# A recommendation tower on eight cores: loads in thirteen pieces behind the gathers, first-layer products one to a step, quotients spread earlier, and the kept part added on VectorE

## The diff under test

W comes in eight pieces instead of four and w1 in four instead of three, and each bulk load from the fourth table on (the last two tables, W, w1 and w2) waits in the sync queue until a further pair of gathers has landed. The turn of a gathered block moves: blocks 5, 6 and 9 are turned one step earlier, blocks 7 and 8 between `sum_pair` and `transform` of their step instead of behind `transform`. First-layer products stand mostly one to a step; `part` is kept at step 16 instead of 18, so the products (3, 0) and (3, 1) move to the end. There, VectorE adds `part` to the bank, where TensorE brought it in by products with the identity, and outputs 2 and 3 go first. In the look-ups the spread quotients get banks of their own order, and are spread one block ahead.

```diff
-W_PARTS = [range(0, 5), range(5, 15), range(15, 35), range(35, NG)]
-W1_PARTS = [range(0, 1), range(1, 3), range(3, 7)]
+W_PARTS = [range(0, 5), range(5, 15), range(15, 22), range(22, 29), range(29, 35), range(35, 42), range(42, 49), range(49, NG)]
+W1_PARTS = [range(0, 1), range(1, 3), range(3, 5), range(5, 7)]
...
+OUTPUTS = (2, 3, 0, 1)
...
-AFTER = (5, 6, 7, 8, 9)
-TURN_STEP = {n: FIRST[n] for n in range(HOT, BLOCKS)}
-TURNED_BEFORE = {step: n for n, step in TURN_STEP.items() if n not in AFTER}
+AFTER = (5, 6, 9)
+TURN_STEP = {n: FIRST[n] - (n in AFTER) for n in range(HOT, BLOCKS)}
+TURNED_BETWEEN = {step: n for n, step in TURN_STEP.items() if n not in AFTER}
...
-LAYER1_AT = {7: [(0, 0)], 9: [(0, 1)], 10: [(1, 0)], 12: [(1, 1)], 15: [(2, 0)], 16: [(2, 1)], 18: [(3, 0), (3, 1)],
-             19: [(0, 2), (0, 3)], 20: [(1, 2), (1, 3)], 21: [(2, 2), (2, 3)], 22: [(3, 2), (3, 3)],
+LAYER1_AT = {7: [(0, 0)], 8: [(0, 1)], 10: [(1, 0)], 12: [(1, 1)], 15: [(2, 0)], 16: [(2, 1)],
+             17: [(0, 2)], 18: [(0, 3)], 19: [(1, 2)], 20: [(1, 3)], 21: [(2, 2)], 22: [(2, 3), (3, 2)], 23: [(3, 3)],
              24: [(4, 2)], 25: [(4, 3)], 26: [(5, 2)], 27: [(5, 3)]}
-PART_STEP = 18
-LATE = range(4, 6)
+PART_STEP = 16
+
+LATE = [(3, 0), (3, 1), (4, 0)], [(4, 1), (5, 0), (5, 1)]
...
+        quotient_banks = [0, 4, 2, 2, 2]
...
+            def after_gathers(n):
+
+                sp.wait_ge(gathered[(n - 1) // ROWS_PER_BLOCK], ((n - 1) % ROWS_PER_BLOCK + 1) * FULL)
...
             load_hot(2)
+
+            after_gathers(2)
             load_hot(3)
+            after_gathers(4)
             load_hot(4)
+            after_gathers(6)
             load_w(0)
             sp.dma_start(ident[:, :], t_ident).then_inc(ident_in, FULL)
+            sp.dma_start(dense[:, :], t_dense).then_inc(dense_in, FULL)
+            after_gathers(8)
             load_w(1)
...
-            sp.wait_ge(gathered[0], ROWS_PER_BLOCK * FULL)
+            after_gathers(10)
             load_w(2)
+            after_gathers(12)
             load_w1(0)
-            sp.wait_ge(gathered[1], ROWS_PER_BLOCK * FULL)
+            after_gathers(14)
+            load_w(3)
...
+            after_gathers(28)
+            load_w1(3)
+            after_gathers(30)
             sp.dma_start(w2[:, :, :], t_w2.rearrange("(t p) h -> p t h", p=P)).then_inc(w2_in, FULL)
...
             def spread_quotients(b):
 
                 if b > 1:
-                    pe.wait_ge(masked, 2 * b - 2)
-                spread_ids(b, 0, [t_ps[:, look_up_banks[2 * b], :, :], t_ps[:, look_up_banks[2 * b + 1], :, :]], q_spread)
+                    pe.wait_ge(ways_kept, (1, 4, 5)[b - 2])
+                spread_ids(b, 0, [t_ps[:, quotient_banks[b], :, :], t_ps[:, quotient_banks[b] + 1, :, :]], q_spread)
...
             for step in range(STEPS):
-                if step in TURNED_BEFORE:
-                    turn(TURNED_BEFORE[step])
                 if step >= LAG:
                     sum_pair(step - LAG)
+                if step in TURNED_BETWEEN:
+                    turn(TURNED_BETWEEN[step])
                 transform(step)
...
             late = late_banks[0]
-            for m in range(2):
-                pe.matmul(late[:, m, :], ident[:, :], part[:, m, :], start=(m == 0), stop=False, skip_group_check=True)
-                for k in LATE:
-                    layer1(late, k, m)
+            for k, m in LATE[0]:
+                layer1(late, k, m, first=((k, m) == LATE[0][0]))
             sum_pair(STEPS - 1)
+            for k, m in LATE[1]:
+                layer1(late, k, m)
             pe.wait_ge(z_kept, ZT)
+            for m in OUTPUTS:
+                last = layer1(late_banks[m // 2], ZT - 1, m)
+                if m % 2:
+                    last.then_inc(mlp_ready, 1)
...
+            for m in OUTPUTS[2:4]:
+
+                act.wait_ge(part_added, m + 1)
+                nc.scalar.activation(h1[:, m, :], both[:, m, :], ACT.Relu, bias=b1[:, m:m + 1]).then_inc(mlp_kept, 1)
...
+            dve.wait_ge(part_kept, 1)
+            dve.wait_ge(mlp_ready, 2)
+            for m in range(2):
+                nc.vector.tensor_tensor(both[:, m, :], late_banks[0][:, m, :], part[:, m, :], ALU.add).then_inc(part_added, 1)
```

More of the change, by code:

```diff
@@ L107 @@
 assert len(TILE_AT) == ZT and len(set(TURN_STEP.values())) == GATHERED
-LAYER1_AT = {7: [(0, 0)], 9: [(0, 1)], 10: [(1, 0)], 12: [(1, 1)], 15: [(2, 0)], 16: [(2, 1)], 18: [(3, 0), (3, 1)],
-             19: [(0, 2), (0, 3)], 20: [(1, 2), (1, 3)], 21: [(2, 2), (2, 3)], 22: [(3, 2), (3, 3)],
+LAYER1_AT = {7: [(0, 0)], 8: [(0, 1)], 10: [(1, 0)], 12: [(1, 1)], 15: [(2, 0)], 16: [(2, 1)],
+             17: [(0, 2)], 18: [(0, 3)], 19: [(1, 2)], 20: [(1, 3)], 21: [(2, 2)], 22: [(2, 3), (3, 2)], 23: [(3, 3)],
              24: [(4, 2)], 25: [(4, 3)], 26: [(5, 2)], 27: [(5, 3)]}
-PART_STEP = 18
-LATE = range(4, 6)
+PART_STEP = 16
+LATE = [(3, 0), (3, 1), (4, 0)], [(4, 1), (5, 0), (5, 1)]
 for step, products in LAYER1_AT.items():
     assert all(TILE_STEP[k] <= step for k, m in products)
-for n, step in TURN_STEP.items():
-    assert n in AFTER
 STARTS = [min(q for q, pair in enumerate(PAIRS) if any(place_of(g) == (Z, 0) for g in pair)) + LAG for Z in range(1, ZT)]
@@ L149, in build_tower @@
         part = sb("part", [P, 2, ROWS])
+        both = sb("both", [P, 2, ROWS])
         y = sb("y", [1, ROWS])
@@ L222, in build_tower @@
         part_kept = sem("part_kept")
+        part_added = sem("part_added")
         mlp_ready = sem("mlp_ready")
@@ L251, in _ @@
             load_hot(2)
+            after_gathers(2)
             load_hot(3)
+            after_gathers(4)
             load_hot(4)
+            after_gathers(6)
             load_w(0)
             sp.dma_start(ident[:, :], t_ident).then_inc(ident_in, FULL)
+            sp.dma_start(dense[:, :], t_dense).then_inc(dense_in, FULL)
+            after_gathers(8)
             load_w(1)
-            sp.dma_start(dense[:, :], t_dense).then_inc(dense_in, FULL)
-            sp.wait_ge(gathered[0], ROWS_PER_BLOCK * FULL)
+            after_gathers(10)
             load_w(2)
+            after_gathers(12)
             load_w1(0)
-            sp.wait_ge(gathered[1], ROWS_PER_BLOCK * FULL)
-            load_w1(1)
-            load_w(3)
-            sp.wait_ge(gathered[2], ROWS_PER_BLOCK * FULL)
+            after_gathers(14)
+            load_w(3)
+            after_gathers(16)
+            load_w(4)
+            after_gathers(18)
+            load_w1(1)
+            after_gathers(20)
+            load_w(5)
+            after_gathers(22)
+            load_w(6)
+            after_gathers(24)
+            load_w(7)
+            after_gathers(26)
             load_w1(2)
+            after_gathers(28)
+            load_w1(3)
+            after_gathers(30)
             sp.dma_start(w2[:, :, :], t_w2.rearrange("(t p) h -> p t h", p=P)).then_inc(w2_in, FULL)
@@ L310, in spread_ways @@
                     if b > 1:
-                        pe.wait_ge(ways_kept, (1, 4, 5)[b - 2])
+                        pe.wait_ge(quotients_kept, b + 1)
                     spread_ids(b, 1, [t_ps[:, 2, :, :], t_ps[:, 3, :, :]], way_spread)
@@ L318, in look_up @@
                 pe.wait_ge(one_hot_built, k + 1)
+                if k > 3:
+                    pe.wait_ge(masked, k - 3)
                 out = t_ps[:, look_up_banks[k], f % 2, :]
@@ L392, in layer1_step @@
                     for c, part_tiles in enumerate(W1_PARTS):
-                        if k == part_tiles[0] and m == 0:
+                        if k == part_tiles[0] and m == (2 if k >= LATE[0][0][0] else 0):
                             pe.wait_ge(w1_in[c], FULL)
@@ L407, in _ @@
             spread_quotients(0)
+            spread_quotients(1)
             spread_ways(0)
-            spread_quotients(1)
             spread_ways(1)
-            for f in range(4):
-                look_up(f)
+            look_up(0)
+            look_up(1)
+            spread_quotients(2)
+            look_up(2)
+            look_up(3)
             spread_ways(2)
-            pe.wait_ge(picks_in, FULL)
             look_up(4)
             look_up(5)
+            pe.wait_ge(picks_in, FULL)
             turn(0)
-            spread_quotients(2)
+            spread_quotients(3)
             look_up(6)
@@ L423, in _ @@
             look_up(9)
-            spread_quotients(3)
+            turn(1)
+            spread_quotients(4)
             look_up(10)
             look_up(11)
-            turn(1)
             spread_ways(4)
[L429 to L433, removed]
+            for f in range(12, 16):
+                look_up(f)
             turn(2)
-            for f in range(16, 20):
-                look_up(f)
+            look_up(16)
+            look_up(17)
             turn(3)
+            look_up(18)
+            look_up(19)
             turn(4)
@@ L452, in _ @@
             late = late_banks[0]
-            for m in range(2):
```

(70 more changed lines are left out.)

## What the kernel has to compute

```python
e = jnp.stack([tbl_0[ids[:, 0]], ..., tbl_39[ids[:, 39]]], axis=1)   # 2048 x 40 x 32
iidx, jidx = jnp.triu_indices(40, k=1)
z = jnp.einsum('bpd,pde,bpe->bp', e[:, iidx, :], bilinear_matrices, e[:, jidx, :])  # 2048 x 780
h = jnp.concatenate([z, dense_ctx], axis=1)          # 2048 x 796
h = jnp.maximum(h @ W_top1 + b_top1, 0.0)            # 512 wide
h = jnp.maximum(h @ W_top2 + b_top2, 0.0)            # 256 wide
y = h @ W_top3
```

## The kernel as it stood

| | before |
|---|---|
| time, median of 3 runs | 137.52 us (137.35 to 138.11) |
| time of the profiled execution | 138.92 us |
| its span on the slowest core (core 4) | 137.1 us |
| spans of all cores | 129.8 to 137.1 us |
| TensorE busy | 117.5 us (86%) |
| VectorE busy | 86.3 us (63%) |
| ScalarE busy | 25.1 us (18%) |
| GpSimd busy | 40.3 us (29%) |
| 27 to 37 us: TensorE, VectorE busy | 8.06, 7.02 us |
| 90 to 93 us: mean granted clock of TensorE | 0.63 of full |

### Profiler output for the unedited kernel

One profiled execution on the slowest core, in us unless ns is written; L12 is line 12 of the kernel. 1 busy time (PEld: TensorE's weight loads), 2 busy tenths in 40 slices (PEclk: granted clock), 3 DMA queues, 4 the chain that ended last, 5 costly groups with the idle time before them and its releaser, 6 DMA issues.

```text
span 137.1 us, 2721 instructions; the slowest of 8 cores (129.8 to 137.1 us)
## 1 busy us (share of the span) xinstructions
PE 117.5 (86%) x1170; PEld 73.8 (54%) x1170; DVE 86.3 (63%) x99; ACT 25.1 (18%) x39; POOL 40.3 (29%) x44
## 2 busy tenths in 40 slices
PE   6999996987748877989889599649999989999894
PEld 5877685767325433645444354336555555557580
DVE  2152979898258798858676589625197749884000
ACT  3564853560200000020011100102001010000242
POOL 2403119453055505053425052445534200000000
PEclk9999999999999999999999999975799999999999
DMA  3899950006700007700025800000000000000000
GB/s 35 271 281 302 328 174 5 5 10 200 275 7 7 10 10 243 302 13 2 8 14 170 298 5 10 10 10 10 14 0 10 10 5 0 0 5 0 0 0 0
DMA packets 4880, 10.48 MB, mean 76 GB/s; under 512 B 1373, under 2 KB 2822, under 8 KB 4614
## 3 DMA queue, kind: packets, MB, share of 16 engines
q1 hardware_dynamic: 3396, 9.64, 21.6%
q0 software_dynamic: 1280, 0.66, 3.2%
q10 hardware_dynamic: 194, 0.03, 0.1%
HBM read 10.32 MB, written 0.00 MB: 75 GB/s over the span
## 4 chain that ended last, share of the span: by engine, by line
DMA 47%; PE 30%; POOL 13%; issue 7%; DVE 1%; ACT 1%
DMA E<-in_tbl,idx 46%; POOL E L284 13%; PE z_ps L381 8%; PE t_ps L367 7%; PE x_ps L387 7%; PE t_ps L468 3%; PE t_ps L387 2%; PE z_ps L347 1%; DMA idx<-in_ids 1%; DVE prod L606 1%; PE z_ps L473 1%; PE t_ps L454 1%; ACT z L485 0%; ACT X L481 0%; ACT y L549 0%
## 5 line engine op out<-in xcount | busy, mean ns | idle before, releaser
L606 DVE TENSOR_TENSOR prod<-t_ps,X 128x1024 f32<-128x1024 f32 x45 | 53.4, 1221 | 24.8 <-issue 12.2
L284 POOL DMA_INDIRECT E<-in_tbl,idx x40 | 40.1, 1003 | 66.7 <-DMA E<-in_tbl,idx 58.2
L367 PE MATMUL t_ps<-X,W 32*128 32x256 f32 x420 | 31.8, 404 | 8.3 <-DVE prod L606 6.5
L381 PE MATMUL z_ps<-prod,picks 128*32 128x256 f32 x420 | 30.3, 393 | 2.4 <-ACT X L481 2.3
L367 PEld LDWEIGHTS t_ps<-X,W 32*128 32x128 f32 x420 | 20.2, 186 | 21.6 <-issue 12.2
L381 PEld LDWEIGHTS z_ps<-prod,picks 128*32 128x32 f32 x420 | 11.9, 110 | 16.2 <-issue 9.7
L387 PE MATMUL x_ps<-z,w 128*128 128x256 f32 x44 | 14.5, 435 | 0.0
L560 DVE TENSOR_SCALAR one_hot<-quotients,cols 128x512 fp32r<-128x512 f32 x26 | 11.4, 492 | 3.9 <-ACT quotients L504 3.8
L328 PE MATMUL t_ps<-one_hot,heads 128*128 128x256 f32 x36 | 9.4, 296 | 2.6 <-issue 1.6
L577 DVE SCALAR_TENSOR_TENSOR picked<-ways,cols,t_ps 128x512 f32<-128x512 f16 x10 | 7.4, 744 | 5.8 <-PE t_ps L322 4.0
L481 ACT ACTIVATE X<-z_ps 128x256 f32<-128x256 f32 x5 | 1.9, 384 | 48.6 <-PE z_ps L347 48.6
(11 more groups left out here) (40 smaller groups left out, 58.1 us busy)
## 6 DMA issues: line engine op xcount, KB each, us to landing
W<-in_w SPq DMA_DIRECT2D x2, 1280.0 KB, 7.5
prod<-in_hot SPq DMA_DIRECT2D x3, 768.0 KB, 10.4
hot<-in_hot SPq DMA_DIRECT2D x2, 512.0 KB, 6.8
w<-in_w SPq DMA_DIRECT2D x2, 512.0 KB, 5.2
w<-in_w SPq DMA_DIRECT2D x1, 1024.0 KB, 5.4
E<-in_tbl,idx POOLq DMA_INDIRECT x40
W<-in_w SPq DMA_DIRECT2D x1, 640.0 KB, 13.9
W<-in_w SPq DMA_DIRECT2D x1, 320.0 KB, 12.7
```

The source lines that it names most:

```text
L284: pool.indirect_dma_start(out=E[:, e, bt, s * EMB:(s + 1) * EMB], out_offset=None, in_=tables[f], in_offset=bass.IndirectOffsetOnAxis(ap=i ...
L367: last = pe.matmul(t_ps[:, bank_of(q, a), h, :], W[rows, g, :], X[rows, GROUPS[g][1], :], start=True, stop=True)
L381: last = pe.matmul(z_ps[a * EMB:(a + 1) * EMB, 0, :], pick[:, EMB - PER - PER * k:2 * EMB - PER - PER * k], prod[:, q % PROD_RING, a, h, : ...
L606: nc.vector.tensor_tensor(product[:, 2 * part:2 * part + 2, :, :], t_ps[:, slot:slot + 2, :, :], target, ALU.mult).then_inc(multiplied, 1)
```

## Forecast, written ahead of the run

Three clocks side by side: gathers, look-ups, then TensorE and VectorE steps; the slowest core's chain ran through gathers to 92.3 us. 137.5 - 1.9 - 2 - 2.3 - 3 - 1.3 - 1 = 126.0, set at 126.5 us for other cores' waits, range 123.0 to 131.5.

## Measured

Change in run time: -4.5%.

The changed kernel takes 133.14 us (median of 10 runs, 130.57 to 133.83), the kernel before 137.98 us beside it (10 runs, 136.96 to 139.94). The ratio is 0.955, with a 95% interval of 0.949 to 0.962, so it is 4 to 5% faster; 126.5 us with at most 131.5 us was forecast. The ratio is taken over undisturbed runs alone and the medians over all runs, and the profiles of the kernels with the old loads and with the products of zeros come from disturbed runs, so that only waits and the clock of single stretches are read from them. The profiled execution took 132.33 us; its slowest core is now core 6, with a span of 130.5 us (core 4 with 137.1 us before).

A forecast was written before the change was run, and what follows sets the result against it.

The forecast's parts named there:

- the 1.9 + 2 us of the forecast: TensorE's one wait for the gather chain, 1.9 us, and the low clock behind it, about 2 us, should both go.
- all the rest: Terms beside the gathers and their clock: copies 2.3 us, waits for VectorE 3, products bringing back the kept part 1.3, look-ups 1.
- Copies of the turned blocks: In the 28 steps, turning blocks earlier or between a step's halves hides TensorE's 2.3 us of waits for copies.
- Waits for VectorE: In the 28 steps, moved turns and single first-layer products remove an estimated 3 of TensorE's 6.5 us of waits.
- The tail: At the end, adding the kept part on VectorE removes the products that bring it back, about 1.3 us.
- The look-ups: In the look-ups until about 37 us, quotients spread ahead fill part of TensorE's idle time: 1 us, an estimate.
- the low clock behind the gather wait: Fourteen products behind that wait took 1.93 us against 1.06 later; about 2 us over that stretch should go, an estimate.
- The rival that did not come: Twelve pieces each hold a gather pair 3.3 us, pushing gathers about 12 us, for about 142 us; slower given 0.06.

## Afterwards

### Why the prediction was wrong: right way, right wait, but the other terms were a third of their size

**The main cause of the gain.** The large loads held up the chain of gathers, and TensorE met it at the turn of block 8. With the loads in small pieces behind single pairs of gathers, this chain left the slowest core's path. With the old loads put back, the changed kernel took 140.75 us beside 139.73 us for the kernel before, and every core waited 2.2 to 12.1 us for gathers. The kernel before with the new loads alone took 137.78 us beside the same 139.73 us, with no such wait in its profile; the ranges of these two overlap. The change as a whole took 133.14 us against 137.98 us. In the two profiles the slowest span fell by 6.6 us: 137.1 us on a core that waited for gathers, 132.5 us on the slowest core that did not, 130.5 us after. By that split the gathers, with the clock that fell behind them, account for 4.6 us, near the 1.9 + 2 us of the forecast, and all the rest for 2.0 us, where the forecast put 7.6 us. The split sets different cores side by side, but two cores of one die before the change bear it out: one that waited 3.5 us for gathers had a span of 134.9 us, its neighbour with the same other waits 129.8 us.

**Each of the remaining terms.** They are read on two cores of one die that ran at full clock and met no gather wait, 129.8 us before and 127.2 us after.
- Copies of the turned blocks, forecast at 2.3 us: TensorE's waits for them went from 2.3 us to nothing. Right in size. With the turns alone put back 1.1 us of them returned, and two cores at full clock took 76.1 us from the first transform to the last, against 74.3 us with the new turns. The time rose by 0.7 us only, within the spread of the runs. So the new places of the turns hide about half of these waits; the single first-layer products, which stand behind three of the five turns, cover the others.
- Waits for VectorE, forecast to fall by 3 of 6.5 us: this is the step that failed most. They went from 3.8 to 4.5 us. The 6.5 us belonged to the one core that was slowest before; other cores had 2.9 to 6.2 us, and the four cores of its die had 5.7 us in the mean before and after. VectorE's products are as long as they were (1221 ns before and after). That TensorE, when it loses less to the copies, comes sooner to them and waits there instead is the likely reason, not a shown one: with the old turns put back, the waits for VectorE were 0.4 us shorter on one core at full clock.
- The tail, forecast at 1.3 us: 0.65 us. The products with the identity went (0.97 us from start to start) and so did a wait of 0.49 us, but the earlier copy of the kept part moved two first-layer products behind the last steps (0.86 us).
- The look-ups, forecast at 1 us: 0.9 us in the other direction on this core. On four of the eight cores the first sixteen look-up records ran at half rate, the lower of the clock's two levels, 3.78 and 3.76 us for eight against 1.99 us later, and the steps started at 37.2 to 37.8 us; on the other four they started at 33.0 to 34.6 us. Before, all eight started at 35.8 to 37.2 us. With the spread quotients moved behind these look-ups none ran wholly at half rate. Over all profiles of this case, 14 of 40 cores with the quotients between these look-ups ran the sixteen wholly at half rate, and none of 24 without, so it is the short products between them that put the rise of the clock off. Moved behind, they brought no lower time all the same: 134.85 us, beside 139.73 us for the kernel before.

**The clock was given back behind the gathers and fell elsewhere.** The forecast took 2 us for the low clock behind the gather wait. In the changed kernel four cores (3, 4, 5 and 6) show a mean clock of 0.72 to 0.73 between 36 and 48 us, where TensorE waits for VectorE in the first steps; before it was two. Where products of zeros filled these waits the clock stayed at 1.00 there on all eight cores, so the idle time is what it falls behind. On one die the low clock there cost 1.9 us from the first transform to the last (76.2 against 74.4 us at full clock), and the kernel with the products of zeros took 1.0 us more than at full clock without them (75.3 us). The time with them, 133.47 us beside 139.73 us before, shows no further gain that can be told from the spread. The Trainium skill, "TensorE: Matmul & The Clock Gate", Part 1: The HAM clock gate, says that the number of products that run before the rise is "run-variable". The trace agrees: one program on eight cores ran the first sixteen look-up records at half rate on some (7.5 us for them) and at full rate on others (1.97 and 1.99 us for each eight).

**Why an earlier start did not show.** Cores that started their steps at 33.0 to 34.6 us had spans of 126.5 to 128.3 us, those that started at 37.2 to 37.8 us had 127.2 to 130.5 us: in the mean, 3.6 us at the start left about 1.5 us at the end. Two of the early ones met the gathers again (2.4 and 2.6 us); another fell to the low clock, and on the fourth VectorE's waits were 8.0 us. The metric is the slowest of eight cores, and each run has another one with some loss. The forecast took its terms from one core's losses and added them, as if the other cores stood still below it.

**The rival that did not come.** The forecast's way to a slower kernel was that each of twelve pieces holds up its pair of gathers by 3.3 us, as a large load does, and so block 8 by about 12 us; twelve times 3.3 us would be 40 us, so the 12 us does not follow from its own price. A pair of gathers beside a small load took up to 4.45 us in one core's chain, against 2.34 us undisturbed, so the pieces do hold pairs up: by 0.7 us a pair in the mean of that chain, where it was 1.3 us in the slowest core's chain before. But the last gather was still issued at 92.0 to 97.3 us instead of 97.5 to 106.3 us. The Trainium skill, "DMA: Bandwidth & Descriptors", Issuing engines are not separate DMA queues, says that transfers from different engines run on the same 16 DMA engines and interleave; the 5.63 us of a pair beside a large load and the 2.34 us of one alone agree.

### What to carry to other kernels

When a load moves off a chain, ask what the next-slowest core or chain does without it: here 4.6 of the 6.6 us between the slowest spans go with the wait and the low clock behind it, and the speed-ups beside it showed no gain while that wait stood. Size a term on a core that has no other loss, as a sum of one bad core's losses promises what the other cores never lost. TensorE's waits for VectorE did not go when TensorE was given less to wait for elsewhere; fewer or shorter products of VectorE might take them away, which no run here tried.

### What the runs showed of the hardware

Eight short products of the spread quotients, 1.03 us long, between the first look-ups were enough to keep TensorE at half rate until about 16 us on four of eight cores, where by the durations it rose at about 10 to 13 us with the look-ups in one run, as in the kernel before. In the other profiled kernels with the quotients in between it was one to four of eight cores. The page's granted clock reads 1.00 there, so the half rate is seen only in the durations (3.78 against 1.99 us for the same eight records). VectorE started one product late on core 6 of the changed kernel, at 85.13 us, 1.2 us after the transform that it waited for had ended (83.94 us). ScalarE, idle for 7.11 us, began its copy of the kept part at 85.10 us. What held VectorE is open and was not tried.
